# The causal mask of the first attention: a GpSimd select on the probabilities against a TensorE matmul into the scores

## The edit

The second pass of the causal layer gets a matmul per half `e` and group `g` that writes the mask (128 partitions, 512 columns) into the bank of scores before the four score matmuls add to it. GpSimd's two selects per batch and their semaphore are gone, and `weighted` waits for the exponential instead.

```diff
--- before.py
+++ after.py
@@ -91,7 +91,7 @@
 
         counts = {"stackT_psum": 2, "stackT_ready": 2, "maxed": self.units, "scores_ready": self.units,
                   "exp_done": self.exps, "shifted_ready": self.exps, "weighted": 2,
-                  "probs_masked": 2 if self.causal else 0, "square_sums": int(self.rope),
+                  "square_sums": int(self.rope),
                   "head_rstd": int(self.rope)}
         return counts.get(what, 1)
 
@@ -182,9 +182,12 @@
                                   m.qT[lo:hi, j, 4 * g:4 * g + 4, :].rearrange("r p q -> r (p q)"),
                                   start=True, stop=True)
                 else:
+                    if L.causal:
+                        pe.matmul(x[:, e, :].rearrange("k (i q) -> k i q", i=4), m.mask_b[:, 0:T],
+                                  m.ident_b[:, :].unsqueeze(1).to_broadcast([T, 4, T]), start=True, stop=False)
                     for i in range(4):
                         t = pe.matmul(x[:, e, T * i:T * (i + 1)], m.kT[lo:hi, j, 4 * g + i, :],
-                                      m.qT[lo:hi, j, 4 * g + i, :], start=i == 0, stop=i == 3)
+                                      m.qT[lo:hi, j, 4 * g + i, :], start=not L.causal and i == 0, stop=i == 3)
         else:
 
             for h in range(2):
@@ -197,9 +200,7 @@
 
     def weighted(b, j, g, pairs=range(4)):
 
-        if L.causal:
-            ge(pe, L.sem("probs_masked"), L.base("probs_masked") + 2 * b + g + 1)
-        elif L.shared_kv:
+        if L.shared_kv:
             ge(pe, L.sem("exp_done"), L.base("exp_done") + 3 * b + 3)
         else:
             ge(pe, L.sem("exp_done"), L.base("exp_done") + 2 * b + g + 1)
@@ -558,14 +559,6 @@
             pool.tensor_tensor(m.hr[:, :], m.hr0[:, :], m.minus_half[:, :], ALU.pow)\
                 .then_inc(L.sem("head_rstd"), 1)
 
-    def mask(b, g):
-        ge_alone(pool, L.sem("exp_done"), L.base("exp_done") + 2 * b + g + 1, s("pool_passed"))
-        p = m.probs[g][:, :, :, :].rearrange("k e i q -> k (e i) q")
-
-        pool.affine_select(out=p, in_=p, compare_op=ALU.is_ge, fill=0.0, base=0,
-                           pattern=[[0, 8], [1, T]], channel_multiplier=-1)\
-            .then_inc(L.sem("probs_masked"), 1)
-
     def input_rstd(b):
         ge(pool, s("x_stats_ready"), b + 1)
         row_rstd(pool, m, b, s("x_rstd_ready"))
@@ -578,9 +571,6 @@
         if L.shared_kv:
             within(k + 4, combine_rstd, pool, m, s)
             within(k + 6, combine_gather, j, pool, m, s)
-        if L.causal:
-            within(k, mask, 0)
-            within(k, mask, 1)
         within(k + 3, head_norms, 1 - j)
         if L.routed:
             within(k + 4, input_rstd)
```

## The computation

```python
qw = (q @ Wq + bq).reshape(B, Tq, H, dh)          # B = 16, Tq = Tk = 128, H = 16, dh = 8
kw = (k @ Wk + bk).reshape(B, Tk, H, dh)
vw = (v @ Wv + bv).reshape(B, Tk, H, dh)
scores = jnp.einsum('bqhd,bkhd->bhqk', qw, kw) / jnp.sqrt(jnp.float32(dh))
causal = jnp.triu(jnp.ones((Tq, Tk), bool), k=1)
scores = jnp.where(causal, -jnp.inf, scores)
probs = jax.nn.softmax(scores, axis=-1)
out = jnp.einsum('bhqk,bkhd->bqhd', probs, vw).reshape(B, Tq, D)
return out @ Wo + bo
```

## The kernel as it stood

| what | value |
|---|---|
| time, median of 3 (lowest to highest) | 1640.87 us (1639.4 to 1641.84) |
| span of the profiled execution | 1643.6 us |
| granted TensorE clock, mean | 0.535 |
| TensorE busy / VectorE / ScalarE / GpSimd, whole span | 68% / 56% / 37% / 34% |
| TensorE busy from 100 to 200 us | 89.17 of 100 us, granted clock 0.50 |
| TensorE busy from 200 to 300 us | 83.33 of 100 us, granted clock 0.50 |
| GpSimd selects (L565) from 20 to 330 us | 30, mean 1095 ns, together 32.1 us |
| TensorE's waits for `rn` (L1374) before `route_transpose` (L1381), 100 to 320 us | 24.6 us in 11 waits, the longest 3.3 us |
| TensorE's idle time before `weighted` (L215), 20 to 330 us | 0.0 us |

### One profiled run, no edit

How to read it: one execution, slowest core, us unless ns; L and a number is a source line. 1 busy time by engine, 2 the same in 40 slices (tenths; PEclk the granted TensorE clock), 3 DMA queues, 4 the chain that set the end, 5 groups by cost and what they waited for, 6 DMA issues and landing times.

```text
span 1643.6 us, 23194 instructions
## 1 busy us (share of the span) xinstructions
PE 1112.1 (68%) x6200; PEld 856.6 (52%) x6217; DVE 921.1 (56%) x3090; ACT 610.2 (37%) x1493; POOL 552.6 (34%) x603
## 2 busy tenths in 40 slices
PE   1898888852861788989883225999993367867213
PEld 1677777741431577777772114888881165642001
DVE  2456666551443555555425875666647846867675
ACT  1454444410321444444431214666652234324010
POOL 1115555677217544442003424344411102320000
PEclk9555555555765555555555555555555555559555
DMA  7601000000552444543000000000000000000000
GB/s 213 178 1 37 28 9 4 2 1 20 159 145 48 39 26 25 26 23 16 1 1 0 0 0 1 1 0 0 0 1 0 0 1 1 0 1 0 1 0 26
DMA packets 49823, 42.56 MB, mean 26 GB/s; under 512 B 19698, under 2 KB 39809, under 8 KB 49754
## 3 DMA queue, kind: packets, MB, share of 16 engines
q0 software_dynamic: 10240, 11.60, 7.9%
q1 hardware_dynamic: 39514, 30.16, 6.6%
HBM read 32.24 MB, written 18.87 MB: 31 GB/s over the span
## 4 chain that ended last, share of the span: by engine, by line
PE 45%; DVE 21%; issue 12%; POOL 7%; DVEq 6%; ACT 3%; DMA 3%; POOLq 1%; SPq 1%; PEldq 0%; ACTq 0%; PEld 0%
PE pO L215 16%; DVE mx L454 4%; POOL slot_rows L1462 4%; PE pO L211 3%; PE pS L159 2%; PE pS L166 2%; DMA slot_results<-region 2%; PE pS L138 2%; PE pS L1156 2%; PE pM L118 2%; DVE region L1189 1%; PE pM L232 1%; POOL region L1657 1%; DVE region L1187 1%; PE pS L131 1%
## 5 line engine op out<-in xcount | busy, mean ns | idle before, releaser
L215 PEld LDWEIGHTS pO<-v,probs 128*128 128x128 f32 x1536 | 357.3, 333 | 6.0 <-ACT probs L345 1.0
L215 PE MATMUL pO<-v,probs 128*128 128x9 f32 x1536 | 351.6, 356 | 0.7 <-ACT probs L345 0.7
L544 POOL TENSOR_TENSOR rstd<-var,minus_half 128x1 f32 (+1 forms) x128 | 76.0, 595 | 546.4 <-DVE var L540 361.6
L454 DVE TENSOR_REDUCE mx<-pS 128x8 f32<-128x1024 f32 (+1 forms) x128 | 139.5, 1090 | 94.9 <-PE pS L159 66.3
L345 ACT ACTIVATE probs<-pX 128x1024 f32<-128x1024 f32 x112 | 112.5, 1023 | 100.5 <-PE pX L193 43.1
L1657 POOL DMA_INDIRECT region<-slot_results,slots x128 | 128.9, 1007 | 42.0 <-issue 41.0
L1462 POOL DMA_INDIRECT slot_rows<-region,slots x128 | 126.2, 986 | 40.2 <-issue 39.9
L480 DVE TENSOR_TENSOR x<-x,pM 128x128 f32<-128x128 f32 (+1 forms) x48 | 13.8, 287 | 221.5 <-PE pM L232 221.5
L338 ACT ACTIVATE qT<-pS 8x1024 bf16<-8x1024 bf16 x96 | 97.5, 1016 | 29.7 <-PE pS L166 28.4
L315 ACT ACTIVATE kT<-pS 128x1024 bf16<-128x1024 bf16 (+1 forms) x48 | 38.8, 809 | 135.6 <-PE pS L131 135.6
L558 POOL TENSOR_TENSOR hr<-hr,minus_half 128x32 f32<-128x32 f32 x16 | 87.6, 5478 | 2.4 <-issue 0.6
(11 more groups left out here) (366 smaller groups left out, 2501.7 us busy)
## 6 DMA issues: line engine op xcount, KB each, us to landing
region<-experts_dram SPq DMA_DIRECT2D x32, 320.0 KB, 3.9
slot_rows<-zeros SPq DMA_DIRECT2D x1, 3072.0 KB, 11.2
region<-slot_rows SPq DMA_DIRECT2D x32, 96.0 KB, 3.1
process_w<-processT_dram SPq DMA_DIRECT2D x1, 2048.0 KB
slot_rows<-region,slots POOLq DMA_INDIRECT x128, 2.1
slot_results<-region SPq DMA_DIRECT2D x32, 64.0 KB, 2.9
region<-slot_results,slots POOLq DMA_INDIRECT x128, 4.0
out_dram<-x SPq DMA_DIRECT2D x1, 1024.0 KB, 5.1
```

What stands on the lines that cost most here:

```text
L215: t = pe.matmul(m.pO[:, 2 * p + e, :], m.probs[g][:, e, i, :], v, start=not L.shared_kv, stop=not L.shared_kv or e == 1)
L454: dve.tensor_reduce(out, src, AX.X, ALU.max).then_inc(L.sem("maxed"), 1)
L544: pool.tensor_tensor(m.rstd[:, b, :], m.var[:, b, :], m.minus_half[:, 0:1], ALU.pow).then_inc(ready, 1)
```

## Measured

New time over old: 1.0143, so slower.

The changed kernel takes 1664.98 us (1663.17 to 1666.79), against 1640.59 us for the kernel before: 1.0143 times as long, 95% interval 1.013 to 1.0156, or 24.4 us more. It is slower, clear of the interval, though by less than 2%.

A forecast was written before the change was run, and what follows sets the result against it. TensorE was taken as the bound where the change acts. Losses of 15 us (steps 0 to 4), 4 (5 to 12), 5 (13 and 14) and about 1 (last) gave 25 us more: 1666 us, range 1648 to 1677.

The forecast's parts named there:

- TensorE was the bound early on: First attention, steps 0 to 4: TensorE nearly without a gap, waiting only 0.32 us for rn; about 3.1 us lost each, 15 us.
- the second pass would cost 2 x 2.18 us: Second pass, each step: 4.36 us in place of 1.38, priced from the first pass's two masks with four score matmuls each.
- the overlap another 0.4: First pass's last matmuls, which overlapped the second pass before: another 0.4 us, making about 3.4 us more per step in all.
- the height of the masks: Second pass: a mask filling all 128 rows between the halves e = 0 and e = 1 should end their running side by side.
- the middle steps would absorb 2.9 of the 3.4 us: Steps 5 to 12: 3.4 us added less 2.9 us of TensorE idle time filled, so 0.5 each, 4 us together.
- the removal would be worth nothing more: Two selects per step removed: TensorE never waited for them before weighted, so this shortens only rn and the wait for it.
- The strongest way to the other side: Masks under the 2.9 us wait: eight middle steps shorten by up to 1.6 us each; early steps hiding masks, 1628; faster 0.05.

## Review

### Why the prediction was right

The prediction was 1666 us in a range of 1648 to 1677, and the kernel took 1664.98. The main cause of the 24.4 us is TensorE's order of work in the first attention. The mask matmuls fill all 128 rows of the array and stand between score matmuls that use 56 rows each. They add their own columns, and they end the side-by-side work of the two halves: the stretch of first- and second-pass matmuls grew from 1.39 to 4.85 us in every step of an engine that was nearly full. Point by point:

- **That TensorE was the bound early on.** Right. The five early steps, which had little or no wait for the routing's normalised rows to fill, took nearly all of the addition: 15.2 us, against 15 forecast. Two small errors cancel in this: the first two steps lost 3.25 us each and the next three 2.9, where 3.1 each had been forecast.
- **That the second pass would cost 2 x 2.18 us, by the first pass's row, and the overlap another 0.4.** Right: 4.31 us against 4.36, and 3.46 us more per step against about 3.4. The 3.46 can be split into estimated parts. In the profile after, a mask behind another 128-row matmul takes 0.43 us and one behind score matmuls 0.54; with the two masks of a group put next to each other the pair takes 0.97, the sum of the two. So a change between 128-row and 56-row matmuls costs about 0.11 us, and the eight that the masks bring 0.88; four masks take 4 x 0.43 = 1.7; the lost side-by-side work is what remains, some 0.9. The Trainium skill says in "TensorEngine Tiling (Array Packing)", Key Properties, that a change of tiling mode drains TensorE; it gives no price, and the 0.11 us per change are in keeping with it.
- **That the height of the masks, and not only their columns, does this.** Argued ahead of the result, and shown after it: masks on the 56 rows of their half, as many and with as many columns (they leave the queries outside these rows unmasked), gave 1625.56 us, and the same 128-row masks put ahead of both halves of a group gave 1631.69 us, 33 us less than the change with the same matmuls. An estimate from the steps at the low clock gives about 19 us of the 33 to the order itself (15 steps at 1.28 us); the rest came along with stretches of a higher clock.
- **That the middle steps would absorb 2.9 of the 3.4 us.** Right: the idle time was filled, and TensorE no longer waits there. Its cause was only in part the selects. The row normalisation on VectorE took 1.90 us while GpSimd's selects ran and 0.35 us without them; but with the selects gone and no masks the wait was still 1.56 us on the mean, against 2.91 before, because the normalisation also waits for GpSimd, which issues eight DMAs ahead of the scale that it needs. That kernel took 1627.58 us, 14 us less than the 1641.66 of the kernel before beside it. The Trainium skill says in "Perfetto Trace Analysis", Optimizing Scalar/DVE Operations, that the two engines share a read port, which some VectorE operations hold alone. The durations agree that one engine held up the other, here GpSimd VectorE; that the port is the reason was not tested. The middle eight steps grew by 2.4 us in all, where 4 had been forecast: the term was mis-sized by 0.2 us a step.
- **That the removal would be worth nothing more.** Right: with the masks added and the selects kept it took 1667.03 us, ratio 1.0151 (1.0135 to 1.0168) to before, beside 1.0143 (1.013 to 1.0156) for the change. TensorE now delays the exponentials, so the selects fall behind the normalisation, which takes 0.34 us with them still there.
- **The strongest way to the other side, 1628 us if the masks stayed under the wait.** It didn't happen here: the masks added 3.46 us a step, more than the wait. The two variants that keep the halves together landed at 1626 and 1632 us, but neither shows this way as it was told. The first leaves part of the masking out. In the second the masks add 3.46 - 1.28 = 2.18 us, under the wait, yet the early steps did not hide them (19.5 us in place of 17.9 at the low clock), and about 14 us of its gain came along with the higher clock.

### What to carry to other kernels

Before work is put on TensorE, look at what runs side by side there: a matmul on all rows between matmuls on part of the rows costs more than its columns, and its place in the order matters: the same matmuls gave 1665 or 1632 us here, against 1641 before, though some 14 of the 33 us between them came along with a higher clock, which was not forecast. Price such a change from a stretch of the same kernel that already has the form, as the masked first pass did here, and subtract the idle time that the new work fills: 3.46 us more work made the middle steps only 0.3 us longer here. Taking away work that was never waited for can still pay (14 us here), when it held up another engine's instruction that is waited for.

### What the runs showed of the hardware

- Matmuls on different rows of the array need not start in program order, by the starts that the profile records. In the kernel before, a second-pass matmul on rows 0 to 55 starts at 105.36 us, ahead of three first-pass matmuls on rows 64 to 119 that stand before it in the program (105.43, 105.53, 105.64).
- The granted clock in a record isn't always the clock that the matmuls ran at. The profile after shows 1.00 from 100 to 300 us; with masks and selects together it shows 0.50 in the same stretch. Yet the steps take 20.95 us in both, the lengths of the two kernels differ by 2 us in 1665, and the 512-column matmuls follow after 0.54 us in both. Lines of the two profiles by stretch, the kernel after first:

```profile
100.00:200.00 100.00, 100.00 (x525) 74.98 (x523) 53.22 (x215) 45.89 (x107) 28.10 (x33) 1.00 0.07 22
```

```profile
100.00:200.00 100.00, 98.20 (x520) 75.03 (x525) 52.91 (x215) 45.97 (x108) 37.91 (x41) 0.50 0.07 22
```

- With the masks of a group ahead of both halves the clock did rise, and there the pace shows it: the mask's matmul is followed after 0.31 us (113.67 to 113.98) in place of 0.54. Before the rise at 113 us TensorE had been busy for 18.90 of 19.26 us; with masks and selects together it was busy for 98.20 of 100 us and the clock stayed at 0.50. With the masks on 56 rows it rose as well, for one step. What makes it rise in the one kernel and not in the other was not tried and stays open.
